# A transposed expert stage with its weights in a ring of four entries: a cross-attention and top-2 mixture block on one Trainium2 core

## The chip, the core and the metric

The kernel runs on one core of a Trainium2 chip. The metric is device time in microseconds (us), the median of three runs. Engines are named as the profile names them: PE is TensorE's matmul, PEld its weight load, DVE VectorE, ACT ScalarE, POOL GpSimd, SP SyncE; SPq is the instruction queue of SP, which issues the copies (DMAs). All data are float32.

## The reference, cut to what matters

`x` and `ctx_1024` are 128 x 64 tokens of 128 values, 8192 tokens in all, which is 64 tiles of 128 tokens.

```
x = x + tanh(g_xattn) * attention(layernorm(x), ctx)      # 16 heads of 8, rotary positions
xt = layernorm(x)                                         # [8192, 128]
logits = xt @ gate_w.T + gate_b                           # 8 experts
top_v, top_i = top_k(logits, 2)
h0 = xt @ w0[e].T + b0[e] ;  h1 = xt @ w1[e].T + b1[e]    # 256 hidden values each
out_e = (h0 * silu(h1)) @ w2[e].T + b2[e]
x = x + tanh(g_ffn) * sum over the two experts of softmax(top_v) * out_e
```

## The kernel before

Three stages follow one another.

The first stage (about 0 to 387 us of the span) goes over the 64 tiles in a software pipeline: attention, second norm, gate, top two experts. POOL scatters every token twice, by indirect copies (L848), into `rows_by_expert` in DRAM, where each expert has its own region. A row holds 128 normed values, its softmax weight and its home slot. During this stage SP also loads the weights of all experts into SBUF (`w01`, `b01`, `w2`, `b2`; the biases are spread over 128 partitions), four copies per expert. At its end DVE makes a list of 136 blocks of 128 rows: for each block where its rows start (`blk_row_i`), and for each lap of eight blocks one word that holds the eight expert numbers (`lap_experts_i`).

The second, the expert stage (about 410 to 655 us), goes over the 136 blocks, in laps of eight; each engine has its own written-out order of steps, and in step k it works on block k minus a lag (`ROWS_T, META, HIDDEN, GLU, ACT_T, RESULT = 0, 1, 1, 2, 3, 4`). For one block: SP loads the rows (L479); PE turns them (transpose, L664), ACT copies them out of PSUM (L785); PE multiplies with the rows as the stationary operand and 512 weight columns moving (L681); DVE adds the bias over 512 columns (L1181); ACT applies silu to 256 (L798); DVE multiplies (L1176); PE turns the product in two transposes (L672), ACT copies it (L790); PE makes the result with two matmuls of 128 columns (L697); DVE adds `b2` (L1195); ACT scales by the row's weight (L802); POOL scatters the result (L921). DVE also copies the home slot and the weight out of the rows (L1168, L1169). The rows have a ring of eight buffers, and SP's only wait ahead of the copy for block j is for `weight_done` of block j - 8:

```
for k in range(quad, quad + 4):
    if again:
        sp.wait_ge(weight_done, 8 * lap + k - 7)
    sp.dma_start(rows[:, k, :], rows_dram[bass.ds(at[k - quad], P), :]).then_inc(r_in[k], 16)
```

SP reads the start addresses from SBUF in groups of four (`listed`, L373), each with a check of its bounds. PE and DVE read the lap words in the same way and take the expert numbers out of them with register arithmetic; their loop body is two laps long, the others' too.

The third stage (655 to 697 us) reads the two results of each token back, adds them and stores the output.

Of the kernel before, what the change touches and what calls it, by code (L numbers as in the profile page):

```python
# [50 lines left out]
ROWS_T, META, HIDDEN, GLU, ACT_T, RESULT = 0, 1, 1, 2, 3, 4  # L51
BLOCK_DRAIN = 4
# [33 lines left out]
def block_steps(engine, lap):  # L86


    def pair(ii, count):
        words = lap(ii, 8, ahead=True)  # L90
        lap(ii + 1, count, words)

    pair(0, 8)
    with engine.Fori(1, BLOCKS // 16) as jj:
        pair(2 * jj, 8)
    pair(BLOCKS // 8 - 1, BLOCK_DRAIN)

# [9 lines left out]

assert BLOCKS // 8 % 2 == 1


def flamingo_block(nc, a, out):
    with ExitStack() as ctx:
# [7 lines left out]
        rows_dram = nc.dram_tensor("rows_by_expert", [E * REGION + P, ROW], F32, kind="Internal").ap()  # L120
        result_dram = nc.dram_tensor("results_by_slot", [2 * TOKENS, D], F32, kind="Internal").ap()
# [33 lines left out]
        w01 = sb("w01", [P, E * 2 * H])  # L155
        b01 = sb("b01", [P, E * 2 * H])
        w2 = sb("w2_sb", [P, E * 2 * D])
        b2 = sb("b2_sb", [P, E * D])
# [62 lines left out]
        place_value = sb("place_value", [P, 8])  # L221
        digits = sb("digits", [P, BLOCKS])
        lap_experts = sb("lap_experts", [P, BLOCKS // 8])
        lap_experts_i = sb("lap_experts_i", [P, BLOCKS // 8 + 1], I32)
        blk_row_i = sb("blk_row_i", [P, BLOCKS], I32)

# [3 lines left out]
        hid = sb("hid", [P, 2, 2 * H])  # L230
        silu = sb("silu", [P, 2, H])
        act_sb = sb("act_sb", [P, 2, H])
# [97 lines left out]
        h_done = sem("hidden_done")  # L330
        hb_done = sem("hidden_biased")
        silu_done = sem("silu_done")
        act_done = sem("act_done")
        at_done = sem("act_turned")
        at_ready = sem("act_t_ready")
# [11 lines left out]
        W_LOADS = 2  # L347
# [23 lines left out]
        def listed(engine, table, first, count, most):  # L371

            return list(nc.values_load_multi_w_load_instructions(  # L373
                table[0:1, bass.ds(first, count)], engines=(engine,), min_val=0, max_val=most)[1])

        def lap_word(engine, ii):

            return listed(engine, lap_experts_i, ii + 1, 1, E ** 8 - 1)[0]

        def last_and_this_lap(engine, ii):  # L380
            if isinstance(ii, int) and ii == 0:
                return None, lap_word(engine, ii)
            return listed(engine, lap_experts_i, ii, 2, E ** 8 - 1)

        def experts_near(words):

            before_lap, now = words

            def expert(i):
                word = now if i >= 0 else before_lap  # L390
                return word // E ** (i % 8) % E
            return expert


        @program.sync
        def _(sp):
# [3 lines left out]
            def load_expert(e, part):  # L400

                if part == 0:
                    sp.dma_start(w01[:, bass.ts(e, 2 * H)], a["w01"][:, bass.ts(e, 2 * H)]).then_inc(w_in2, 16)
                elif part == 1:
                    sp.dma_start(w2[:, bass.ts(e, 2 * D)], a["w2"][:, bass.ts(e, 2 * D)]).then_inc(w_in2, 16)
                elif part == 2:
                    sp.dma_start(b01[:, bass.ts(e, 2 * H)], wide(a["b01"][bass.ts(e, 2 * H)], P)).then_inc(w_in2, 16)
                elif part == 3:
                    sp.dma_start(b2[:, bass.ts(e, D)], wide(a["b2"][bass.ts(e, D)], P)).then_inc(w_in2, 16)
# [34 lines left out]
            for part in range(4):  # L444
                load_expert(0, part)
# [15 lines left out]
            sp.dma_start(rows_dram[E * REGION:E * REGION + P, :], pad_rows[:]).then_inc(pads, 16)  # L461
            sp.wait_ge(pad_ready, 1)
# [5 lines left out]
            sp.wait_ge(list_ready, 2)  # L468
# [4 lines left out]
            def load_blocks(lap, again):  # L473
                for quad in (0, 4):
                    at = listed(mybir.EngineType.SP, blk_row_i, 8 * lap + quad, 4, E * REGION)
                    for k in range(quad, quad + 4):
                        if again:
                            sp.wait_ge(weight_done, 8 * lap + k - 7)
                        sp.dma_start(rows[:, k, :], rows_dram[bass.ds(at[k - quad], P), :]).then_inc(r_in[k], 16)  # L479
# [34 lines left out]
        def _(pe):  # L514
# [4 lines left out]
            pe.wait_ge(setup_done, 1)  # L519

# [133 lines left out]

            pe.wait_ge(w_in2, 64 * E)
            pe.wait_ge(list_ready, 2)

            def block_step(ii, k, expert, hidden_at):
                if block_runs(ii, k, ROWS_T):
                    j = block(ii, k, ROWS_T)  # L660
                    pe.wait_ge(r_in[k], 16 * ii + 16)
                    if block_runs(ii, k, ROWS_T + 2):
                        pe.wait_ge(rt_ready, j - 1)
                    nc.tensor.transpose(ps[:, 2 + k % 2, 0:P], rows[:, k, 0:D], ident[:]).then_inc(rt_done, 1)  # L664
                if block_runs(ii, k, ACT_T):
                    j = block(ii, k, ACT_T)
                    r = (k - ACT_T) % 2
                    pe.wait_ge(act_done, j + 1)
                    if block_runs(ii, k, ACT_T + 2):
                        pe.wait_ge(at_ready, j - 1)  # L670
                    for c in range(2):
                        last = nc.tensor.transpose(ps[:, 4 + r, c * P:(c + 1) * P],  # L672
                                                   act_sb[:, r, c * P:(c + 1) * P], ident[:])
                    last.then_inc(at_done, 1)
                if block_runs(ii, k, HIDDEN):
                    j = block(ii, k, HIDDEN)
                    r = (k - HIDDEN) % 2
                    pe.wait_ge(rt_ready, j + 1)
                    if block_runs(ii, k, HIDDEN + 2):
                        pe.wait_ge(hb_done, j - 1)  # L680
                    nc.tensor.matmul(ps[:, r, :], rows_t[:, r, :], w01[:, bass.ds(hidden_at, 2 * H)],  # L681
                                     start=True, stop=True).then_inc(h_done, 1)


                result_at = next_at = None
                if block_runs(ii, k, RESULT):
                    result_at = nc.snap(expert(k - RESULT) * (2 * D), engines=[mybir.EngineType.PE])
                if k < 7 and block_runs(ii, k + 1, HIDDEN):
                    next_at = nc.snap(expert(k + 1 - HIDDEN) * (2 * H), engines=[mybir.EngineType.PE])
                if block_runs(ii, k, RESULT):  # L690
                    j = block(ii, k, RESULT)
                    r = (k - RESULT) % 2
                    pe.wait_ge(at_ready, j + 1)
# [7 lines left out]
                return next_at  # L701

            def lap(ii, count, words=None, ahead=False):
                words = words or last_and_this_lap(mybir.EngineType.PE, ii)
                expert, next_words = experts_near(words), (words[1], None)
                hidden_at = expert(-HIDDEN) * (2 * H) if block_runs(ii, 0, HIDDEN) else None
                for k in range(count):
                    hidden_at = block_step(ii, k, expert, hidden_at)
                    if ahead and k == 4 and block_runs(ii, 8, ROWS_T):
                        next_words = (words[1], lap_word(mybir.EngineType.PE, ii + 1))  # L710
                return next_words
# [5 lines left out]
        def _(act):  # L717
# [7 lines left out]
            act.wait_ge(setup_done, 1)  # L725

# [54 lines left out]
            def block_step(ii, k):  # L781
                if block_runs(ii, k, ROWS_T):
                    j = block(ii, k, ROWS_T)
                    act.wait_ge(rt_done, j + 1)
                    nc.scalar.copy(rows_t[:, k % 2, :], ps[:, 2 + k % 2, 0:P]).then_inc(rt_ready, 1)  # L785
                if block_runs(ii, k, ACT_T):
                    j = block(ii, k, ACT_T)
                    r = (k - ACT_T) % 2
                    act.wait_ge(at_done, j + 1)
                    nc.scalar.copy(act_t[:, r].rearrange("p c t -> p (c t)"),  # L790
                                   ps[:, 4 + r, 0:2 * P]).then_inc(at_ready, 1)
                if block_runs(ii, k, HIDDEN):
                    j = block(ii, k, HIDDEN)
                    r = (k - HIDDEN) % 2
                    act.wait_ge(hb_done, j + 1)
# [9 lines left out]
            def lap(ii, count, words=None, ahead=False):  # L805
# [7 lines left out]
        def _(pool):  # L813
# [112 lines left out]
            def lap(ii, count, words=None, ahead=False):  # L926
# [340 lines left out]
```

## Time and profile before

| what | us |
|---|---|
| three runs | 698.08, 699.09 (median), 699.85 |
| the profiled execution, its own time | 698.65 |
| its span (first to last instruction) | 696.9 |
| PE busy over the span | 575.9 (83%) |
| DVE, ACT, POOL busy | 559.3, 450.3, 448.9 |

The profile is of one execution. A row of the groups of instructions names line, engine and operation, the tiles (output <- input), the shape, and behind "|" busy time, mean duration and the idle time in front of it with what ended it. Matmul records overlap, so their starts tell the pace, not their durations. In the timeline a row with x4 stands for four instructions from the first start to the last end. The granted clock is TensorE's, where 1.00 is 2.4 GHz and 0.50 is 1.2 GHz.

### The profile page before, as it was taken

Reading aid. Unit: us, or ns where it says so; the run is one execution under the profiler, and the core shown is the slowest. Engines: PE = TensorE matmul, PEld = TensorE weight load, DVE = VectorE, ACT = ScalarE, POOL = GpSimd, SP = SyncE. Lnnn points to the kernel's source line nnn. Section 1 sums busy time; section 2 is a strip of 40 time slices with the busy share of each in tenths; the row PEclk is TensorE's granted clock in tenths of the full one; section 3 lists DMA queues with packets and bytes.
Section 4 is the critical chain, followed back from the end, with each engine's and each line's share of the span. In section 5 each row is a group of like instructions: output and inputs, shape, how many; then the busy total and the mean of one; then the engine's idle time right before and its main releaser. Section 6 shows DMA issues by size and latency. Waiting matters only on the chain.

```text
span 696.9 us, 22937 instructions
## 1 busy us (share of the span) xinstructions
PE 575.9 (83%) x5834; PEld 408.8 (59%) x5835; DVE 559.3 (80%) x1872; ACT 450.3 (65%) x1214; POOL 448.9 (64%) x643
## 2 busy tenths in 40 slices
PE   0789999999999999999983039999999999999400
PEld 0457777677777777777752016667666676666200
DVE  6579999999999999999982618878787887888342
ACT  1468888888888888888883016666666666666300
POOL 5533377878878787888877624555555555556465
PEclk9999999999999999999995559999999999999855
DMA  3221223313223232221110222222222222222299
GB/s 95 86 81 54 71 67 86 88 58 100 65 84 83 60 109 63 70 69 51 40 38 31 69 54 78 74 81 72 76 77 72 74 76 75 78 68 64 85 337 315
DMA packets 71904, 58.75 MB, mean 84 GB/s; under 512 B 13980, under 2 KB 63519, under 8 KB 71856
## 3 DMA queue, kind: packets, MB, share of 16 engines
q1 hardware_dynamic: 63152, 41.16, 21.2%
q0 software_dynamic: 8448, 16.93, 7.1%
q8 instruction: 23, 0.38, 0.2%
q14 instruction: 25, 0.20, 0.1%
q10 hardware_dynamic: 256, 0.07, 0.1%
HBM read 32.21 MB, written 22.23 MB: 78 GB/s over the span
## 4 chain that ended last, share of the span: by engine, by line
PE 57%; DVE 14%; issue 10%; POOL 7%; DMA 5%; SPq 4%; ACT 2%; DVEq 1%; ACTq 1%; POOLq 0%
PE ps L681 16%; PE ps L697 8%; PE ps L611 5%; PE ps L537 5%; PE ps L551 5%; PE ps L672 4%; POOL rows_by_expert L848 3%; DVE peak L1020 3%; DMA k_bd<-results_by_slot 3%; PE ps L595 3%; PE ps L664 2%; SPq L432 2%; PE ps L584 2%; DVE probs L1027 2%; PE ps L631 1%
## 5 line engine op out<-in xcount | busy, mean ns | idle before, releaser
L921 POOL DMA_INDIRECT results_by_slot<-yw,home_i x136 | 133.7, 983 | 115.5 <-issue 66.9
L848 POOL DMA_INDIRECT rows_by_expert<-routed,place_i x128 | 126.5, 988 | 37.0 <-issue 33.0
L681 PE MATMUL ps<-w,rows_t 128*128 x272 | 144.5, 613 | 0.0
L697 PEld LDWEIGHTS ps<-w_sb,act_t 128*128 128x128 f32 x544 | 81.8, 191 | 64.4 <-issue 61.9
L798 ACT ACTIVATE silu<-hid 128x256 f32<-128x256 f32 x136 | 56.6, 416 | 81.1 <-DVE hid L1181 76.1
L1181 DVE TENSOR_TENSOR hid<-ps,b 128x512 f32<-128x512 f32 x136 | 93.9, 691 | 7.4 <-PE ps L681 2.7
L733 ACT COPY probs_t<-ps 128x512 f32<-128x512 f32 x128 | 68.9, 589 | 31.0 <-PE ps L551 30.9
L551 PEld LDWEIGHTS ps<-ident,probs 128*128 128x128 f32 x512 | 54.7, 141 | 54.7 <-issue 35.5
L697 PE MATMUL ps<-w_sb,act_t 128*128 x544 | 82.9, 275 | 0.3 <-ACT act_t L790 0.3
L1020 DVE TENSOR_REDUCE peak<-ps 128x16 f32<-128x1024 f32 x64 | 77.5, 1212 | 3.4 <-PE ps L537 3.3
L1027 DVE TENSOR_TENSOR probs<-ps,peak 128x1024 f32<-128x1024 f32 x64 | 78.4, 1224 | 0.2
L537 PE MATMUL ps<-k_bd,q_rot 64*64 64x512 f32 x512 | 69.7, 613 | 8.0 <-DVE probs L1027 4.4
L611 PE MATMUL ps<-turned,kq_by_dim 128*128 128x256 f32 x256 | 74.0, 412 | 2.4 <-ACT turned L737 1.8
L1176 DVE TENSOR_TENSOR act_sb<-hid,silu 128x256 f32<-128x256 f32 x136 | 57.9, 426 | 20.2 <-ACT silu L798 14.8
L771 ACT ACTIVATE probs<-probs 128x512 f32<-128x512 f32 x128 | 72.9, 618 | 1.2 <-DVE probs L1027 0.8
L551 PE MATMUL ps<-ident,probs 128*128 128x128 f32 x512 | 70.3, 280 | 2.4 <-ACT probs L771 2.3
L664 PE MATMUL ps<-ident,rows 128*128 128x128 f32 x136 | 38.0, 280 | 32.3 <-DMA rows<-rows_by_expert 26.1
L802 ACT ACTIVATE yw<-y_sb,weight 128x128 f32<-128x128 f32 x136 | 52.6, 387 | 1.5 <-DVE y_sb L1195 1.4
L672 PE MATMUL ps<-ident,act_sb 128*128 128x128 f32 x272 | 52.9, 276 | 0.6 <-DVE act_sb L1176 0.5
L999 DVE TENSOR_TENSOR rope_mul<-ps,by_dim 128x512 f32<-128x512 f32 x64 | 44.1, 689 | 11.5 <-PE ps L611 9.3
L737 ACT COPY turned<-ps 128x512 f32<-128x512 f32 x75 | 45.2, 603 | 12.1 <-PE ps L565 8.5
L611 PEld LDWEIGHTS ps<-turned,kq_by_dim 128*128 128x128 f32 x256 | 44.4, 193 | 12.4 <-issue 1.7
(139 smaller groups left out, 1214.9 us busy)
## 6 DMA issues: line engine op xcount, KB each, us to landing
rows<-rows_by_expert SPq DMA_DIRECT2D x136, 65.0 KB, 1.8
k_bd<-results_by_slot SPq DMA_DIRECT2D x16, 512.0 KB, 5.1
x_sb<-in_x SPq DMA_DIRECT2D x64, 64.0 KB, 2.4
ctx_in<-in_ctx SPq DMA_DIRECT2D x64, 64.0 KB, 2.1
k_bd<-k_rot SPq DMA_DIRECT2D x256, 16.0 KB
out<-x_sb SPq DMA_DIRECT2D x16, 256.0 KB, 4.4
results_by_slot<-yw,home_i POOLq DMA_INDIRECT x136
w<-in_w SPq DMA_DIRECT2D x8, 256.0 KB
```

The lines of the kernel that those rows point to most:

```text
L537: last = nc.tensor.matmul(score_ps[64 * b:64 * b + 64, u, :], q_rot[rows_u, n, 2 * h + b, :], k_bd[rows_u, n, :, P * h + 64 * b:P * h + 64 ...
L551: last = nc.tensor.transpose(pt_ps[:, u, j * P:(j + 1) * P], probs[:, r, u, 2 * j:2 * j + 2, :].rearrange("p h k -> p (h k)"), ident[:])
L611: last = nc.tensor.matmul(proj_ps[:, 256 * turn:256 * turn + 256], w[:, turn, :], turned[:, r:r + 2, src, :], start=True, stop=True)
L672: last = nc.tensor.transpose(ps[:, 4 + r, c * P:(c + 1) * P], act_sb[:, r, c * P:(c + 1) * P], ident[:])
L681: nc.tensor.matmul(ps[:, r, :], rows_t[:, r, :], w01[:, bass.ds(hidden_at, 2 * H)], start=True, stop=True).then_inc(h_done, 1)
L697: last = nc.tensor.matmul(ps[:, 6 + r, 0:D], act_t[:, r, c, :], w2[:, bass.ds(result_at + c * D, D)], start=(c == 0), stop=(c == 1))
L771: nc.scalar.activation(v, v, ACT.Exp, scale=SCALE).then_inc(exp_done, 1)
L848: nc.gpsimd.indirect_dma_start(out=rows_dram, out_offset=bass.IndirectOffsetOnAxis(ap=place_i[:, r, slot:slot + 1], axis=0), in_=routed[:, ...
L921: nc.gpsimd.indirect_dma_start(out=result_dram, out_offset=bass.IndirectOffsetOnAxis(ap=home_i[:, r, :], axis=0), in_=yw[:, r, :], in_offs ...
L1020: nc.vector.tensor_reduce(peak[:, r], v, AX.X, ALU.max).then_inc(peak_done, 1)
L1027: nc.vector.tensor_tensor(probs[:, r], v, peak[:, r].unsqueeze(3).to_broadcast([P, 2, 8, S]), ALU.subtract).then_inc(shifted, 1)
L1181: nc.vector.tensor_tensor(hid[:, r, :], ps[:, r, :], b01[:, bass.ds(hidden_at, 2 * H)], ALU.add).then_inc(hb_done, 1)
```

## The change

The expert stage is turned: the weights become the stationary operand, and the turned rows move (128 columns), so that the hidden values come out already transposed. The two transposes of the product and ACT's copy of them go. Biases become one value per partition and are put in by ACT's silu (its `bias` operand) and by DVE's `scalar_tensor_tensor`, which take their operands straight from PSUM; DVE's add over 512 columns goes. The h1 half is computed first, and has a semaphore of its own.

The weights no longer stay in SBUF. In the first stage SP copies them from DRAM to `weights_by_expert` in DRAM, 900 values a row (three copies per expert instead of four; the bias columns are made by one transpose, one ACT copy and one more copy). In the expert stage SP loads an entry of 128 x 900 values (461 KB) into a ring `wall` of four, for each block in turn; the copy is skipped (`cond`) where block j - 4 had the same expert, since the entry then already holds it. Ahead of the entry for block j, SP waits for `yb_done` of block j - 4. The list holds one number per block (16 x row start + 2 x expert + new), read eight at a time without bounds checks. The registers of PE and DVE for expert numbers go, and the loop body is one lap. The lag of RESULT is 3 instead of 4.

```
-ROWS_T, META, HIDDEN, GLU, ACT_T, RESULT = 0, 1, 1, 2, 3, 4
-BLOCK_DRAIN = 4
+ROWS_T, META, HIDDEN, GLU, RESULT = 0, 1, 1, 2, 3
+BLOCK_DRAIN = 3
+WALL = 2 * H + 2 * D + D + 4
...
+        wall_dram = nc.dram_tensor("weights_by_expert", [E * P, WALL], F32, kind="Internal").ap()
+        wall = sb("wall", [P, 4, WALL])
...
+            sp.dma_start(b01_rows[:], a["b01"].rearrange("(r p) -> r p", p=P)).then_inc(w_in, 16)
...
-            for part in range(4):
+            for part in range(3):
                 load_expert(0, part)
...
+            sp.wait_ge(b_cols_done, 1)
+            sp.dma_start(wall_dram.rearrange("(e p) c -> p e c", p=P)[:, :, 2 * H + 3 * D:WALL],
+                         b01_cols[:].rearrange("p (e c) -> p e c", c=4)).then_inc(w_in2, 16)
...
             def load_blocks(lap, again):
...
+                code = listed(mybir.EngineType.SP, blk_row_i, 8 * lap, 8, 16 * E * REGION + 15,
+                              "the list is made from counts of rows on the chip, 128 to a block, clamped to the last expert")
+                for k in range(8):
+                    if again:
+                        sp.wait_ge(weight_done, 8 * lap + k - 7)
+                    sp.dma_start(rows[:, k, :], rows_dram[bass.ds(code[k] // 16, P), :]).then_inc(r_in[k], 16)
+                    if again or k >= 4:
+                        sp.wait_ge(yb_done, 8 * lap + k - 3)
+                    sp.dma_start(wall[:, k % 4, :], wall_dram[bass.ds(code[k] // 2 % 8 * P, P), :],
+                                 cond=code[k] % 2).then_inc(wall_in[k % 4], 16)
```

PE's step, with the rows' transpose first as before:

```
                 if block_runs(ii, k, RESULT):
...
+                    q = (k - RESULT) % 4
+                    pe.wait_ge(act_done, j + 1)
...
                     for c in range(2):
                         last = nc.tensor.matmul(ps[:, 6 + r, 0:D], act_t[:, r, c, :],
-                                                w2[:, bass.ds(result_at + c * D, D)], start=(c == 0), stop=(c == 1))
+                                                wall[:, q, 2 * H + c * D:2 * H + (c + 1) * D],
+                                                start=(c == 0), stop=(c == 1))
                     last.then_inc(y_done, 1)
+                if block_runs(ii, k, HIDDEN):
...
+                    pe.wait_ge(rt_ready, j + 1)
+                    pe.wait_ge(wall_in[q], 16 * (2 * ii + (k - HIDDEN) // 4) + 16)
+                    if block_runs(ii, k, HIDDEN + 2):
+                        pe.wait_ge(act_done, j - 1)
+                    for w, done in ((1, h1_done), (0, h0_done)):
+                        for c in range(2):
+                            last = nc.tensor.matmul(ps[:, 2 * r + w, c * P:(c + 1) * P],
+                                                    wall[:, q, w * H + c * P:w * H + (c + 1) * P],
+                                                    rows_t[:, r, :], start=True, stop=True)
+                        last.then_inc(done, 1)
```

ACT and DVE:

```
-                    nc.scalar.activation(silu[:, r, :], hid[:, r, H:2 * H], ACT.Silu).then_inc(silu_done, 1)
+                    for c in range(2):
+                        nc.scalar.activation(silu[:, r, c, :], ps[:, 2 * r + 1, c * P:(c + 1) * P], ACT.Silu,
+                                             bias=wall[:, (k - HIDDEN) % 4, WALL - 2 + c:WALL - 1 + c] if c == 0 else
+                                             wall[:, (k - HIDDEN) % 4, WALL - 1:WALL]).then_inc(silu_done, 1)
...
-                    nc.vector.tensor_tensor(act_sb[:, r, :], hid[:, r, 0:H], silu[:, r, :], ALU.mult).then_inc(act_done, 1)
...
+                    dve.wait_ge(h0_done, j + 1)
+                    dve.wait_ge(silu_done, 2 * j + 2)
...
+                    for c in range(2):
+                        last = nc.vector.scalar_tensor_tensor(
+                            act_t[:, r, c, :], ps[:, 2 * r, c * P:(c + 1) * P], wall[:, (k - GLU) % 4, WALL - 4 + c:WALL - 3 + c],
+                            silu[:, r, c, :], ALU.add, ALU.mult)
+                    last.then_inc(act_done, 1)
```

## Rows read from the trace of the kernel before

**Rows 1.** The page: busy us (share of the span) and instructions of each engine.

```profile
PE 575.9 (83%) x5834; PEld 408.8 (59%) x5835; DVE 559.3 (80%) x1872; ACT 450.3 (65%) x1214; POOL 448.9 (64%) x643
```

**Rows 2.** Stretches: bounds, length, busy PE, PEld, DVE, ACT, POOL, granted clock, DMA share, GB/s.

```profile
361.00:364.00 3.00, 2.45 (x50) 1.73 (x46) 1.98 (x15) 2.71 (x7) 2.59 (x4) 1.00 0.13 44
364.00:367.00 3.00, 1.26 (x9) 0.96 (x10) 1.28 (x9) 1.53 (x3) 1.75 (x4) 0.90 0.03 5
468.00:496.00 28.00, 27.12 (x146) 18.74 (x144) 23.07 (x80) 18.34 (x65) 15.71 (x16) 1.00 0.28 77
660.00:697.00 37.00, 0.00 (x0) 0.00 (x0) 12.71 (x16) 0.00 (x0) 20.79 (x16) 0.50 0.95 330
```

**Rows 3.** The chain that ended last: start, length, what; around one loop boundary.

```profile
464.76 0.86 PE ps L681 x2
465.62 0.45 PE ps L697 x4
466.07 0.92 issue
...
467.62 0.97 PE ps L681 x2
...
495.61 0.97 PE ps L681 x2
```

**Rows 4.** Timeline of one block, PE and DVE: start, us, engine, line, operation.

```profile
509.94 0.61 PE L697 MATMUL ps<-w_sb,act_t 128*128 x4
510.38 0.27 PE L664 MATMUL ps<-ident,rows 128*128 128x128 f32 x1
510.49 0.38 PE L672 MATMUL ps<-ident,act_sb 128*128 128x128 f32 x2
510.71 1.05 PE L681 MATMUL ps<-w,rows_t 128*128 x2
```

**Rows 5.** The expert stage's groups of instructions: busy us, mean ns, idle before them.

```profile
L802 ACT ACTIVATE yw<-y_sb,weight 128x128 f32<-128x128 f32 x136 | 52.6, 387 | 1.5 <-DVE y_sb L1195 1.4
L785 ACT COPY rows_t<-ps 128x128 f32<-128x128 f32 x136 | 33.3, 245 | 28.0 <-PE ps L664 27.6
```

**Rows 6.** Instructions of one source line: duration in ns min/median/max, first and last start.

```profile
L664 PE MATMUL ps<-ident,rows x136: 269/273/477, 411.9 to 646.1; 128*128 128x128 f32 x136
L479 SPq DMA_DIRECT2D rows<-rows_by_expert x136: 332/333/518, 410.1 to 636.0; - x136
DMA to landing us min/median/max: 1.7/1.8/1.9
```

**Rows 7.** Timeline of SP's queue: consecutive copies for the rows, and DVE's releasing copy.

```profile
411.18 0.33 SPq L479 DMA_DIRECT2D rows<-rows_by_expert  x1
411.70 0.33 SPq L479 DMA_DIRECT2D rows<-rows_by_expert  x1
...
501.08 0.14 DVE L1169 COPY weight<-rows 128x1 f32<-128x1 f32 x1
501.39 0.33 SPq L479 DMA_DIRECT2D rows<-rows_by_expert  x1
```

**Rows 8.** Line 373 on SP's queue at a loop boundary (426.3 to 428.95 us).

```profile
L373 SPq FUSED_REGOPS  x4: 147/150/157, 427.6 to 428.4; - x4
L373 SPq TENSOR_LOAD <-blk_row_i x1: 421/421/421, 427.1 to 427.1; - x1
```

**Rows 9.** Timeline: SP's copy before that boundary; PE, DVE and POOL in the drain.

```profile
426.21 0.33 SPq L479 DMA_DIRECT2D rows<-rows_by_expert  x1
652.18 0.71 PE L697 MATMUL ps<-w_sb,act_t 128*128 x4 [0.30 <-ACT act_t L790]
653.02 0.29 DVE L1195 TENSOR_TENSOR y_sb<-ps,b_sb 128x128 f32<-128x128 f32 x1 [0.71 <-PE ps L697]
655.33 0.98 POOL L921 DMA_INDIRECT results_by_slot<-yw,home_i  x1 [0.30 <-issue]
```

**Rows 10.** DMA issues by line: KB each, median us from issue to landing.

```profile
by_row<-in_by_row SPq DMA_DIRECT2D x1, 456.5 KB, 3.1
alike<-in_alike SPq DMA_DIRECT2D x1, 69.0 KB, 3.4
```

More of the change, by code:

```diff
@@ L86, in block_steps @@
 def block_steps(engine, lap):
[L89 to L96, printed above, removed]
+    lap(0, 8)
+    with engine.Fori(1, BLOCKS // 8) as ii:
+        lap(ii, 8)
+    lap(BLOCKS // 8, BLOCK_DRAIN)
 def block(ii, k, lag):
@@ L329, in flamingo_block @@
         rt_ready = sem("rows_t_ready")
-        h_done = sem("hidden_done")
-        hb_done = sem("hidden_biased")
+        wall_in = [sem(f"expert_in{i}") for i in range(4)]
+        b_turned = sem("bias_columns_turned")
+        b_cols_done = sem("bias_columns_copied")
+        h1_done = sem("hidden1_done")
+        h0_done = sem("hidden0_done")
         silu_done = sem("silu_done")
-        act_done = sem("act_done")
-        at_done = sem("act_turned")
-        at_ready = sem("act_t_ready")
+        act_done = sem("act_t_ready")
         y_done = sem("y_done")
@@ L369, in all_counted, with listed @@
             return values
-        def listed(engine, table, first, count, most):
+        def listed(engine, table, first, count, most, safe=None):
             return list(nc.values_load_multi_w_load_instructions(
[L374 to L392, printed above, removed]
+                table[0:1, bass.ds(first, count)], engines=(engine,), min_val=0, max_val=most,
+                skip_runtime_bounds_check_because=safe)[1])
         @program.sync
@@ L663, in block_step @@
                         pe.wait_ge(rt_ready, j - 1)
[L664 to L689, printed above, removed]
+                    nc.tensor.transpose(ps[:, 4 + k % 2, 0:P], rows[:, k, 0:D], ident[:]).then_inc(rt_done, 1)
                 if block_runs(ii, k, RESULT):
@@ L697, in block_step, with lap @@
                         last = nc.tensor.matmul(ps[:, 6 + r, 0:D], act_t[:, r, c, :],
-                                                w2[:, bass.ds(result_at + c * D, D)], start=(c == 0), stop=(c == 1))
+                                                wall[:, q, 2 * H + c * D:2 * H + (c + 1) * D],
+                                                start=(c == 0), stop=(c == 1))
                     last.then_inc(y_done, 1)
[L701 to L706, printed above, removed]
+                if block_runs(ii, k, HIDDEN):
+                    j = block(ii, k, HIDDEN)
+                    r = (k - HIDDEN) % 2
+                    q = (k - HIDDEN) % 4
+                    pe.wait_ge(rt_ready, j + 1)
[8 more added lines that the diff above has]
+                        last.then_inc(done, 1)
+            def lap(ii, count):
                 for k in range(count):
[L708 to L711, printed above, removed]
+                    block_step(ii, k)
             block_steps(pe, lap)
@@ L725, in _ @@
             act.wait_ge(setup_done, 1)
+            act.wait_ge(b_turned, 1)
+            nc.scalar.copy(b01_cols[:], ps[:, 0, 0:4 * E]).then_inc(b_cols_done, 1)
             def step(ii, k):
@@ L784, in block_step @@
                     act.wait_ge(rt_done, j + 1)
[L785 to L791, printed above, removed]
+                    if block_runs(ii, k, ROWS_T + 2):
+                        act.wait_ge(h0_done, j - 1)
+                    nc.scalar.copy(rows_t[:, k % 2, :], ps[:, 4 + k % 2, 0:P]).then_inc(rt_ready, 1)
                 if block_runs(ii, k, HIDDEN):
@@ L803, in block_step, with lap @@
                                          scale=weight[:, (k - RESULT) % 8, :]).then_inc(yw_done, 1)
-            def lap(ii, count, words=None, ahead=False):
+            def lap(ii, count):
                 for k in range(count):
@@ L924, in block_step, with lap @@
                         oob_is_err=False).then_inc(y_out[r], 16)
-            def lap(ii, count, words=None, ahead=False):
+            def lap(ii, count):
                 for k in range(count):
@@ L1194, in block_step, with lap @@
                         dve.wait_ge(yw_done, j - 1)
[L1195 removed]
+                    nc.vector.tensor_tensor(y[:, (k - RESULT) % 2, :], ps[:, 6 + (k - RESULT) % 2, 0:D],
+                                            wall[:, (k - RESULT) % 4, 2 * H + 2 * D:2 * H + 3 * D],
                                             ALU.add).then_inc(yb_done, 1)
[L1198 to L1203 removed]
+            def lap(ii, count):
                 for k in range(count):
[L1205 to L1208 removed]
+                    block_step(ii, k)
             block_steps(dve, lap)
```

99 lines of the change are left out of this document (29 added, 70 removed).

## The prediction, made before the changed kernel was run

> **What bounds the kernel now.** I read the page first: PE is busy for 83% of the span, more than any other engine [rows 1]. Then the chain that ended last: from 413 to 633 us it lies almost wholly on PE; between two loop boundaries PE never stops [rows 3]. The timeline of one block gives the pace: L697 holds 0.44 (509.94 to 510.38), L664 0.11, the two transposes of L672 0.22 [rows 4], L681 undisturbed 0.86 [rows 3], together 1.63. PE is busy for 27.12 of 28.00 us, at 2.4 GHz [rows 2]. Sixteen blocks take 495.61 - 467.62 = 28.0 us, 1.75 each; what is over 16 x 1.63 = 26.1 is the boundary of the two-lap loop, where the chain shows PE's queue with 0.92 us of nothing but issue [rows 3], and small stumbles over register arithmetic. From the first to the last transpose of a block (L664) it is 646.1 - 411.9 = 234.2 us for 135 steps [rows 6]. That is what the change has to beat: 1.735 us a step. The rows aren't waited for: their copy is issued up to seven blocks ahead.
>
> **What PE gains.** The change takes out the two transposes, 0.22 us a block. The hidden product has the same 512 columns in another shape: four matmuls of 128 instead of one of 512. L697 shows that shape, two matmuls with their weight loads in 0.44 us, so four cost 0.88 against 0.86. PE's block falls to 0.11 + 0.44 + 0.88 = 1.43 us. ACT would do a copy of 0.245, two silus of 128 values with a per-partition operand and the scaling, both like L802 at 0.387 [rows 5]: 0.245 + 3 x 0.387 = 1.41 us if nothing overlapped, less if it does. DVE loses its longest instruction and does about 1.1 us (two PSUM operations and the add at 0.29 each [rows 9], two small copies). If PE set the pace, the stage would be some 20 to 27 us shorter.
>
> **What the change puts in front of it.** SP's queue is in order, and per block it now holds: copy of rows(j); wait for yb_done of block j - 4; copy of entry(j), or its skip; copy of rows(j + 1). So rows(j + 1) can't be issued before block j - 4 has its biased result. The wait is not "two blocks ahead" for the rows, but a loop. PE's step starts with the transpose T and waits there for the rows; behind T in the same step stands RESULT with a lag of three. So block j - 4's result comes in step j - 1, and its end allows T(j + 1): two steps have to hold this chain, from T(j - 1) to T(j + 1):
> - T, 0.11 [rows 4]
> - RESULT's two matmuls from a stop to the end of DVE's add of b2: 652.18 to 653.02 + 0.29 [rows 9] = 1.13
> - from the end of the releasing DVE instruction to the start of SP's copy: 501.39 - (501.08 + 0.14) = 0.17 [rows 7]
> - register work for the entry's address and condition: the expert number is divided, masked and multiplied out of the code. The rows' present arithmetic is hidden in the 0.17; a fused group of register operations takes up to 0.15 [rows 8]. I take 0.10, bounds 0.05 and 0.40
> - the entry's copy to the start of the next rows' copy: 411.70 - 411.18 = 0.52 when it is sent, 0.33 of it the copy instruction itself [rows 6, 7]. For most blocks the copy is skipped, and no row shows a skipped copy. Bounds: 0.19 (no instruction at all) and 0.52 (as dear as a sent one). I take the middle, 0.36, since the instruction is still there and must still raise its semaphore, but makes no descriptors; both ends go into the range
> - the copy of the rows to the first matmul on them: 411.9 - 410.1 for the first block, 1.8 from issue to landing at the median, 1.7 to 1.9 [rows 6]; I take 1.83.
>
> Sum 0.11 + 1.13 + 0.17 + 0.10 + 0.36 + 1.83 = 3.70, and 0.05 for dividing the rows' own start out of the code: 3.75 us for two steps, 1.88 us a step. PE needs 1.43 of it and would wait for the rows in nearly every step. With the bounds it is 0.11 + 1.13 + 0.17 + 0.05 + 0.19 + 1.7 = 3.35 (1.68 a step) to 0.11 + 1.13 + 0.17 + 0.40 + 0.52 + 1.9 + 0.15 = 4.38 (2.19).
>
> The Trainium skill ("DMA: Bandwidth & Descriptors", section "Anatomy of one DMA") puts a copy's fixed cost at about 2.0 us, most of it the receipt of the last write, plus bytes over 436 GB/s. As an estimate from that page the 66.6 KB of rows would take 2.15 us, 0.3 more than the row shows, and the stage would be about 68 x 0.3 = 20 us longer still, 772 us in all. The trace has the same copy at 1.8, and I keep to the row; the page's point, that the fixed part can't be hurried and has to be overlapped, is what this loop breaks.
>
> **The lap boundary.** SP reads the next lap's eight numbers between entry(8L - 1) and rows(8L), now in that loop. Before, with seven blocks of lead, it cost nothing. The old boundary: the copy at 426.21 ends at 426.54; the load from SBUF starts at 427.1 (loop arithmetic and branch) and takes 0.42 [rows 8, 9]. Four groups of checks from 427.6 to 428.5 go. So rows(8L) would start at about 427.7 and not 0.19 after the copy's end: 1.0 us more for each lap. If eight numbers need two loads, 1.4; below, 0.8. One chain of every second step takes the whole delay and doesn't win it back, since T(8L + 2) hangs on T(8L). A lap is then 4 x 3.75 + 1.0 = 16.0 us against 14.0, and the span from first to last T is 16 x 16.0 + 7 x 1.88 = 269.2 us, 35 more than 234.2.
>
> **New entries.** Eight experts fill four entries once each: 32 copies of 461 KB, 28 of them in the course of the stage. The rows behind such a copy wait for it. Near rows: 456.5 KB takes 3.1 us, 1.3 more than rows; a copy of 69 KB right behind it takes 3.4, 1.6 more [rows 10]. Part of it is passed already when the rows are issued 0.5 us later. I take 1.1 per copy, and with the full 0.52 instead of 0.36, 1.3 us for each; two steps share it, as the chain is of two steps: 28 x 0.65 = 18 us. Bounds 5 (28 x 0.17, only the issue) and 28 x 1.0 = 28. The bandwidth is there: four entries and the other traffic are 2.4 MB in some 9 us, 265 GB/s, against 330 in the last stage [rows 2]. On the order of copies the Trainium skill ("DMA: Bandwidth & Descriptors", section "Queues, rings and completion order") says that each DMA engine takes a queue's descriptors in ring order; by that the rows lie wholly behind the entry (the dearer bound), and the 3.4 us of `alike` speak for it.
>
> **The rest.** First stage: one SP copy fewer per lap and 256 KB less each, one copy, one transpose and one ACT copy more in the set-up, beside DVE's tables that the first tile waits for; 0, bounds -3 and +2. The 1024 small writes of bias columns are issued ahead of SP's wait for the end of the first stage (`pad_ready`), which covers them; without that cover they would cost about one copy like the rows', 1.8 us. Start of the expert stage: no checks for the first numbers (-0.8), but the first product waits for entry(0), issued 0.5 after rows(0), 3.1 us long: +1 in all. The drain from the last T to the last scatter, 655.33 - 646.1 = 9.2 us [rows 6, 9], loses a step: -1.5. DVE's list has one operation more, under POOL's last scatters: 0.
>
> Sum against the profiled execution, 698.65 us (span 696.9 and 1.75 around it): 698.65 + 35.0 + 18 + 1 - 1.5 = 751.2. The median of the runs, 699.09, is 0.4 above the profiled one: 752 us.
>
> **Rivals.**
> - *Faster: the rows come in time.* If copies were issued early enough, PE sets the pace with 1.43 and about 1 us per lap: 135 x 1.43 + 16 x 1.0 = 209, with the rest as above 673 us. For it: every engine has room. Against it: T(j + 1) would need the chain of 3.75 within 2.86; even the lower bound is 3.35. It decides if SP's order isn't as I read it. 0.05.
> - *Lower bounds together.* Skips cost nothing, and new entries only their issue: lap 4 x 3.35 + 0.8 = 14.2, span 16 x 14.2 + 7 x 1.68 = 239.0; 698.65 + 4.8 + 5 - 0.5 + 0.4 = 708. With the chain at 3.55 in place of 3.75 and the rest as forecast it is 738. As low as 720 or below: 0.09.
> - *PE's clock falls.* PE is busy for 1.43 of (269 + 18) / 135 = 2.13 us on average, 67%, with holes of 0.5 to 2 us, where it was 97% over such a stretch. The trace: in 361 to 364 us PE was busy for 82% at 1.00; in the next 3 us, busy for 42%, the mean granted clock was 0.90 [rows 2], so it began to fall. At 1.2 GHz PE's block is 2 x 1.43 = 2.86 and PE is the bound: 135 x 2.86 + 16 = 402, 168 more than before: 867 us if it holds throughout; half the time, about 810. 67% is nearer to 82 than to 42: 0.08.
> - *Upper bounds.* Skip as dear as a copy and register work of 0.4: 4 x 4.38 + 1.4 = 18.9 a lap, span 16 x 18.9 + 7 x 2.19 = 317.7, 83.5 more, and 28 for the entries: 810 us. Halfway from 752 it is 781. Beyond that: 0.07.
>
> **Chances.** The forecast with its own range of 720 to 781 holds 0.71, lower bounds 0.09, rows in time 0.05, clock 0.08, beyond halfway to the upper bounds 0.07. The range 709 to 790 leaves out about 0.18. A difference of 0.3% (2.1 us) is about what a measurement of this kernel can tell from none: faster 0.06 (the first rival and 0.01 of the second), same 0.01, slower 0.93.
>
> **What would show it.** In the profile after: T (the transpose in front, with its weight load) idle for the DMA of the rows in nearly every block, together 40 us or more; steps in pairs of about 3.75 us; a wait of SP for DVE's b2 add in most blocks; a longer step every eighth; PE busy for about 65 to 70% of the stage at 1.00; a rows copy of about 3 us where an entry was sent. Wrong would be: PE without a stop between laps (first rival), matmuls twice as long in mid-stage (clock), or steps of 1.8 whose wait ends with ACT or DVE, which would put the loop elsewhere. If skipped copies have no record or one far under 0.3 us, the 0.36 was too dear.

## The result, and the profile after

The changed kernel takes 767.4 us (median of 4 runs, 766.5 to 769.6) beside 699.5 us for the kernel before on the same chip (698.1 to 700.6): ratio 1.098, interval 1.095 to 1.101. It is slower by 68 us. The forecast was 752 us, with a range of 709 to 790. The sign and the loop that causes it came out as forecast; the size was 15 us short. The profiled execution took 766.96 us, with a span of 765.2.

First the page of the changed kernel: busy us and share of each engine, then the shares of the chain that ended last, and below them lines of its answer by groups of instructions in the expert stage (395 to 735 us), with the idle time in front of each group and what ended it. L644 is T, the transpose in front of a step; L653 is RESULT; L667 the turned product.

```profile
PE 575.0 (75%) x6379; PEld 457.3 (60%) x6379; DVE 502.4 (66%) x1863; ACT 451.5 (59%) x1215; POOL 449.0 (59%) x643
...
PE 33%; DMA 23%; DVE 13%; issue 12%; SPq 10%; POOL 5%; ACT 1%; DVEq 1%; ACTq 1%; POOLq 0%
...
L667 PE MATMUL ps<-rows_t,wall 128*128 128x128 f32 x1088 | 148.3, 281 | 0.0
...
L644 PE MATMUL ps<-ident,rows 128*128 128x128 f32 x136 | 44.8, 329 | 100.9 <-DMA rows<-rows_by_expert 99.3
```

PE's busy time is the same as before, 575.0 against 575.9 us [rows 1], spread over 68 us more. All of its new idle time stands in front of one instruction, T, and ends with the DMA of the rows: 99.3 us. Some 25 us of that is the wait for the first block. Before, L664, the same transpose, was fed seven blocks ahead. The chain, which lay on PE from end to end of this stage [rows 3], now goes round through DMA, DVE and SP's queue.

Next the stretches of the changed kernel (columns as in [rows 2]): the stage from its first to its last T, one lap without new entries, and 9.5 us in which entries were sent.

```profile
411.90:715.80 303.90, 228.33 (x1736) 205.18 (x1736) 136.55 (x670) 155.27 (x536) 128.48 (x131) 0.97 0.37 106
502.00:518.00 16.00, 13.29 (x104) 11.88 (x104) 7.99 (x40) 9.28 (x32) 7.85 (x8) 1.00 0.23 62
536.00:545.50 9.50, 5.86 (x47) 5.10 (x45) 3.85 (x20) 4.45 (x15) 2.95 (x3) 1.00 0.70 214
```

PE is busy for 75% of the stage, at a granted clock of 0.97 over all and of 1.00 in both later stretches, which is 2.4 GHz. The stage begins at 0.50 (1.2 GHz), as before the change. Behind new entries the clock falls to it three times more, for some 3 us each; the first lines are stretches inside the three, the others the transposes T in front, with the hole before each in brackets:

```profile
439.50:442.50 3.00, 2.95 (x13) 2.66 (x13) 0.50 (x3) 1.13 (x4) 0.25 (x1) 0.50 0.55 193
682.00:685.00 3.00, 3.00 (x16) 3.00 (x15) 1.02 (x5) 1.49 (x6) 0.98 (x1) 0.50 0.09 22
699.00:702.00 3.00, 3.00 (x15) 3.00 (x15) 0.42 (x3) 1.09 (x4) 0.00 (x0) 0.50 0.34 123
...
439.42 0.47 PE L644 MATMUL ps<-ident,rows 128*128 128x128 f32 x1 [2.00 <-DMA rows<-rows_by_expert]
...
680.45 0.33 PE L644 MATMUL ps<-ident,rows 128*128 128x128 f32 x1 [1.79 <-DMA rows<-rows_by_expert]
...
698.78 0.46 PE L644 MATMUL ps<-ident,rows 128*128 128x128 f32 x1 [2.40 <-DMA rows<-rows_by_expert]
```

From first to last T it is now 303.8 us (411.95 to 715.79) where it was 234.2 [rows 6]: 69.6 us more. The drain gave 2.3 us back, and the first stage ends where it ended: first T at 411.95 and 411.9.

Then the chain of the changed kernel over a lap and the beginning of the next (start, length, what; small pieces left out). Read it as a loop: T, RESULT, DVE's add of b2, SP's register work and its copy instruction for the entry (L460), the arithmetic for the rows (L457), the transfer of the rows, T.

```profile
506.05 0.33 PE ps L644
506.38 0.47 PE ps L653 x4
506.87 0.30 DVE y_sb L1146
507.19 0.29 SPq L460
...
507.67 0.08 SPq L460
507.80 0.10 SPq L457
507.99 1.85 DMA rows<-rows_by_expert
509.89 0.33 PE ps L644
...
513.63 0.33 PE ps L644
...
514.45 0.30 DVE y_sb L1146
...
515.25 0.08 SPq L460
...
515.72 0.52 SPq L364
516.35 0.10 SPq L457
516.55 1.78 DMA rows<-rows_by_expert
...
518.45 0.32 PE ps L644
```

PE's product (L667), the instruction that fills PE most, isn't in this part of the chain; it has 2.6% of it from 420 to 715 us. One round takes two steps, 3.84 us here (506.05 to 509.89). The lap boundary stands in another round: 4.82 us (513.63 to 518.45), with the load of eight numbers (L364, 0.52) between entry and rows.

SP's queue of the changed kernel: what it waited for (us in total, times, longest), and the duration in ns (min/median/max) of the entry's copy instruction and of the register work in front of it.

```profile
SPq L460 <- DVE y_sb L1146: 111.3, 118, 3.8
...
L460 SPq FUSED_REGOPS  x272: 42/164/298, 410.5 to 715.1; - x136
L460 SPq DMA_DIRECT2D wall<-weights_by_expert x136: 84/84/360, 410.9 to 715.2; - x136
```

A skipped copy isn't free and isn't as dear as a sent one: 84 ns against some 333.

### The profile page after: what moved, and what is told of

Its sections match the earlier page's. It is cut to its first block, busy times and chain, and to the rows that moved or that the text cites. A ratio compares the mean times of both kernels' runs of the same rounds, so it can differ in the third digit from the quotient of the medians.

```text
span 765.2 us, 23436 instructions
## 1 busy us (share of the span) xinstructions
PE 575.0 (75%) x6379; PEld 457.3 (60%) x6379; DVE 502.4 (66%) x1863; ACT 451.5 (59%) x1215; POOL 449.0 (59%) x643
## 4 chain that ended last, share of the span: by engine, by line
PE 33%; DMA 23%; DVE 13%; issue 12%; SPq 10%; POOL 5%; ACT 1%; DVEq 1%; ACTq 1%; POOLq 0%
DMA rows<-rows_by_expert 18%; PE ps L595 5%; PE ps L521 5%; PE ps L535 5%; PE ps L653 5%; SPq L460 4%; DMA k_bd<-results_by_slot 3%; PE ps L644 3%; DVE peak L982 3%; PE ps L579 3%; POOL rows_by_expert L812 2%; DVE y_sb L1146 2%; SPq L406 2%; PE ps L568 2%; DVE probs L989 2%
## 5 line engine op out<-in xcount | busy, mean ns | idle before, releaser
L667 PE MATMUL ps<-rows_t,wall 128*128 128x128 f32 x1088 | 148.3, 281 | 0.0
L1137 DVE SCALAR_TENSOR_TENSOR act_t<-ps,wall,silu 128x128 f32<-128x128 f32 x272 | 82.9, 346 | 88.9 <-ACT silu L760 80.1
L667 PEld LDWEIGHTS ps<-rows_t,wall 128*128 128x128 f32 x1088 | 137.0, 198 | 0.0
L760 ACT ACTIVATE silu<-ps,wall 128x128 f32<-128x128 f32 x272 | 84.9, 363 | 85.1 <-PE ps L667 83.9
L644 PE MATMUL ps<-ident,rows 128*128 128x128 f32 x136 | 44.8, 329 | 100.9 <-DMA rows<-rows_by_expert 99.3
L644 PEld LDWEIGHTS ps<-ident,rows 128*128 128x128 f32 x136 | 19.5, 143 | 122.9 <-DMA rows<-rows_by_expert 97.1
L752 ACT COPY rows_t<-ps 128x128 f32<-128x128 f32 x136 | 36.0, 265 | 91.0 <-PE ps L644 90.0
L1146 DVE TENSOR_TENSOR y_sb<-ps,wall 128x128 f32<-128x128 f32 x136 | 39.4, 290 | 73.8 <-PE ps L653 72.5
L653 PE MATMUL ps<-wall,act_t 128*128 128x128 f32 x544 | 86.9, 283 | 0.5 <-DVE act_t L1137 0.5
L653 PEld LDWEIGHTS ps<-wall,act_t 128*128 128x128 f32 x544 | 72.7, 194 | 2.0 <-DVE act_t L1137 0.7
```

The lines of the kernel that those rows point to most:

```text
L644: nc.tensor.transpose(ps[:, 4 + k % 2, 0:P], rows[:, k, 0:D], ident[:]).then_inc(rt_done, 1)
L667: last = nc.tensor.matmul(ps[:, 2 * r + w, c * P:(c + 1) * P], wall[:, q, w * H + c * P:w * H + (c + 1) * P], rows_t[:, r, :], start=True, ...
L760: nc.scalar.activation(silu[:, r, c, :], ps[:, 2 * r + 1, c * P:(c + 1) * P], ACT.Silu, bias=wall[:, (k - HIDDEN) % 4, WALL - 2 + c:WALL - ...
L1137: last = nc.vector.scalar_tensor_tensor(act_t[:, r, c, :], ps[:, 2 * r, c * P:(c + 1) * P], wall[:, (k - GLU) % 4, WALL - 4 + c:WALL - 3 + c],
```

## The experiments

All were timed against the kernel before. The diffs are cut to the lines that matter. The theory: SP's order makes a loop over two steps, because rows(j + 1) can't be issued before block j - 4 has its result. The rivals: the change's other parts (turned matmuls, two silus, the skip, the new entries' bytes) cost the time.

### The rows out of the loop: three blocks ahead, and one

In short form, not the kernel's own lines:

```diff
-                    rows(j);  wait yb_done of j - 4;  entry(j)
+                    rows(j + AHEAD);  wait yb_done of j - 4;  entry(j)
+            # AHEAD = 3 or 1; a lap reads its numbers in two groups of eight
```

> The changed kernel, but SP issues the rows of block j + 3 ahead of the wait and the entry of block j (in place of the rows of block j). Loop theory (the rows' copy stands behind a wait for the result of four blocks earlier, and T waits for it): T hardly waits for rows any more, PE sets the pace with about 1.45 us a step and 1 us a lap, 12.6 us a lap instead of 16.5; with the new entries at their old cost of 25 us the time is 767 - 66 = 701, range 690 to 715. Rival 1 (the loss is the entries themselves, their copies and their skips): 760 or more. Rival 2 (the turned stage is slower by its own engines' order): 755 or more, and T's wait turns into waits for ACT or DVE.

Measured, three ahead: 715.2 us, ratio 1.023 (1.021 to 1.025). So 52 of the 68 us go with the order of two copies on one queue; the same bytes, entries and matmuls are left. Against the rivals this decides for the loop. But it isn't the 701 that I expected. A group, two stretches and the timeline of this kernel around a change of expert (L683 is the product, L461 the entry's copy, L456 the rows'; the last line has its idle time in brackets):

```profile
L683 PE MATMUL ps<-rows_t,wall 128*128 128x128 f32 x1088 | 152.1, 284 | 43.8 <-DMA wall<-weights_by_expert 33.5 <-issue 9.5 <-ACT rows_t L768 0.7
...
519.00:523.00 4.00, 2.44 (x11) 2.44 (x12) 0.16 (x1) 1.03 (x4) 0.00 (x0) 0.53 0.94 314
523.00:526.00 3.00, 3.00 (x16) 3.00 (x15) 1.25 (x7) 1.33 (x5) 0.98 (x1) 0.50 0.39 94
...
512.60 0.08 SPq L461 DMA_DIRECT2D wall<-weights_by_expert  x1
515.89 0.33 SPq L456 DMA_DIRECT2D rows<-rows_by_expert  x1
516.82 0.34 SPq L461 DMA_DIRECT2D wall<-weights_by_expert  x1
...
520.57 2.07 PE L683 MATMUL ps<-rows_t,wall 128*128 128x128 f32 x8 [4.64 <-DMA wall<-weights_by_expert]
```

With the rows in time, the next wait is that for the entry: 33.5 us in front of the product. At this lap boundary SP spends 3.3 us (512.60 to 515.89) on reading its two groups of numbers, and only then sends the entry; the product starts 3.75 us after the entry's issue, and PE has stood for 4.64 us. After that hole PE goes on at 1.2 GHz: the eight matmuls of the product take 2.07 us, the same ones 1.06 a step earlier, at a granted clock of 0.50 to 0.53. In this kernel the clock falls three times within the stage, each time behind a hole in front of the product (4.64, 4.55 and 2.29 us). So my 701 left out that an entry in a ring of four has little lead of its own. Laps without new entries take 12.86 us (502.34 to 515.20), with every step at 1.45 but one.

> As e1, but the rows go only one block further ahead (block j + 1 ahead of the entry of block j). Loop theory: the chain of 3.9 us now has three steps to lie in, 1.3 a step, so PE's 1.43 sets the pace within a lap; the reading of the numbers at the lap boundary (now two groups of eight, 1.5 us) still shows in part: 700 to 720, a little above e1. Rival 1 and rival 2: within 10 us of the changed kernel (767).

Measured, one ahead: 733.0 us, ratio 1.049 (1.044 to 1.054), above the 700 to 720 expected. Its T still waits 55 us for the rows (the first block's 25 among them) and its product 15 us for entries. One block of lead is enough for the loop alone: in the lap from 508.62 to 522.93, without new entries, the first step takes 4.09 us, the second 1.52 and the six others 1.45 each. That the rest comes from SP's reads of numbers at lap boundaries (that first step) and from entries ahead of the rows in the ring is argued from where the waits stand, not tested. Part of it is the clock, which, after the start of the stage, is at 1.2 GHz in five stretches, about 24 us in all; what that costs wasn't separated.

### No new entries

```diff
-            nc.vector.tensor_tensor(blk_new[:, 4:], blk_em[:, 4:], blk_em[:, 0:BLOCKS - 4], ALU.not_equal).then_inc(lst, 1)
+            nc.vector.tensor_tensor(blk_new[:, 4:], blk_em[:, 4:], blk_em[:, 4:], ALU.not_equal).then_inc(lst, 1)
```

> The changed kernel, but after the first four no entry is sent again (the flag 'new' is zero from block 4 on; all blocks then compute with expert 0's weights, that part of the computation is left out). Order, waits and skipped copies stay. Loop theory: laps stay at 16.5 us, only the 28 late entries' cost goes, 25 us: 742. Rival 1: 700 or less, most of the loss goes. Rival 2: 760 to 767.

Measured: 743.7 us, ratio 1.065 (1.062 to 1.067). The entries' 28 copies cost 767.4 - 743.7 = 23.7 us, 0.85 each; the other 44 us stay without them. The 23.7 hold the three falls of the clock too, since this kernel has none (granted clock 1.00 from 420 to 699 us). They are the small part: in the changed kernel the laps with four new entries and no fall take 19.74, 19.91 and 19.63 us (from 534.96, 554.70 and 624.35) beside some 16.5, 0.8 us an entry. Where a copy is sent, the changed kernel's chain shows the rows behind it (L460 now 0.33, and 3.81 for the rows where 1.8 is usual; two entries had gone out, at 562.15 and 564.24):

```profile
564.24 0.33 SPq L460
...
564.82 3.81 DMA rows<-rows_by_expert
...
568.67 0.33 PE ps L644
```

### The loop alone, in the kernel before

```diff
-                        if again:
-                            sp.wait_ge(weight_done, 8 * lap + k - 7)
+                        if again or k >= 6:
+                            sp.wait_ge(yb_done, 8 * lap + k - 5)
```

> The kernel before, with one wait exchanged in SP's loop: rows(j) wait for the result of block j - 6 with b2 added (yb_done) instead of the weight of block j - 8. This puts the loop alone on the old stage, also over two steps: T to RESULT's end 1.63 + 0.17, DVE's add 0.3, SP 0.17, copy 1.83, 4.1 us for two steps, and both readings of four numbers (1.4 and 2.1 us) in each lap: 19.9 us a lap against 14.0, 699 + 100 = 799, range 765 to 810. Rival 1 and rival 2: no change, 699.

Measured: 780.6 us, ratio 1.115 (1.112 to 1.118). Nothing of the change is in this kernel but the dependence: rows after a result, two steps round. It alone makes the old stage 81 us slower, in pairs of 4.7 us, though 18 us below my 799. Here SP's wait and the chain, one round of the loop (L479 is the rows' copy, L1195 the add of b2):

```profile
SPq L479 <- DVE y_sb L1195: 184.2, 124, 6.8
...
500.39 0.28 DVE y_sb L1195
...
500.83 1.84 DMA rows<-rows_by_expert
...
502.71 0.33 PE ps L664
...
504.98 0.29 DVE y_sb L1195
```

### The register work ahead of the wait

```diff
+                    at = nc.snap(code[k] // 2 % 8 * P, engines=[mybir.EngineType.SP])
+                    new = nc.snap(code[k] % 2, engines=[mybir.EngineType.SP])
                     if again or k >= 4:
                         sp.wait_ge(yb_done, 8 * lap + k - 3)
```

> The changed kernel, but SP works out the entry's row and its condition ahead of the wait for the result, where it idles; what is left behind the wait is half of the register instructions. Loop theory: every instruction that leaves the loop shortens two steps by its time. The chain of the changed kernel shows 0.48 us from the end of DVE's add to the entry's copy; if 0.15 to 0.3 of it goes, 68 pairs give 10 to 20 us: 748 to 757. Rival 1 and rival 2: 767.

Measured: 748.0 us, ratio 1.071 (1.069 to 1.074), 19.4 us below the changed kernel. The chain of this kernel has 0.26 us from the end of the add to the entry's copy (L462), where the changed one has 0.50:

```profile
509.36 0.30 DVE y_sb L1148
...
509.68 0.14 SPq L462
...
509.92 0.08 SPq L462
```

68 rounds by 0.24 are 16 us; a lap without new entries takes some 15.5 us instead of 16.5, 17 us over the 17 laps. The rest isn't accounted for; the clock falls once in this kernel's stage instead of three times. It shows that SP's register work between the wait and the rows is in the loop.

### A ring of eight

The rows stay where the change put them; only the wait looks back eight blocks, to a result that has long been there.

```diff
-        wall = sb("wall", [P, 4, WALL])
+        wall = sb("wall", [P, 8, WALL])
...
-                        sp.wait_ge(yb_done, 8 * lap + k - 3)
+                        sp.wait_ge(yb_done, 8 * lap + k - 7)
```

> The changed kernel with one size changed: a ring of eight entries instead of four, so that both copies of block j wait for block j - 8 only; SP's order is as in the change. Loop theory: the chain of 3.9 us has six steps to lie in and no longer binds, neither does the reading of the numbers; PE sets the pace with 1.45 a step and about 1.3 at a lap boundary, 12.9 a lap, 219 us for the laps. The price is 60 entries instead of 32: eight in a row bring 461 + 131 KB per block, at 330 GB/s 14.4 us for eight blocks, 1.5 to 3 us per change of expert and 5 at the start. In all 767 - 65 = 702, range 693 to 712. If the entries were the main loss (rival 1), it would be above 767, since nearly twice as many are sent.

Measured: 669.4 us, ratio 0.957 (0.955 to 0.958): 30 us faster than the kernel before, and the fastest of those that compute every block with its own expert. It even sends more copies: 64 instead of 32, since each of eight places is filled once per expert (the 60 that I expected was a miscount; this kernel's hardware DMA queue moved 68.59 MB, and that of the kernel below, which sends eight, 42.78). Chain and one stretch of this kernel:

```profile
471.32 0.11 PE ps L644
471.43 0.45 PE ps L653 x4
471.87 0.89 PE ps L667 x8
472.77 0.11 PE ps L644
...
470.00:516.00 46.00, 46.00 (x415) 46.00 (x415) 30.21 (x160) 33.91 (x128) 31.27 (x32) 1.00 0.54 170
```

The step is 0.11 + 0.45 + 0.89 = 1.45 us, and over 32 blocks, four lap boundaries among them, PE doesn't stop once. My 702 had two mistakes, both too dear: 1.3 us of PE for each lap boundary, most of which was really the reading and checking of numbers that this kernel doesn't do on PE, and the cost of entries.

> As e5, but after the first eight no entry is sent (all blocks compute with the first entries' weights; that part of the computation is left out). It shows the floor of the turned stage in this form: 219 us for the laps and 5 at the start, 688, range 682 to 696. The difference to e5 is the price of 52 entries when they are sent early; by bandwidth alone 10 to 20 us.

Here only the first eight entries are sent, so that blocks are computed with the wrong expert's weights. Measured: 662.8 us, ratio 0.948 (0.946 to 0.950), where I had 688. The 56 further entries (not 52) cost 6.6 us together, 0.12 each, against 0.85 in the ring of four: a copy of the same size costs a seventh where nothing waits behind it.

> The ring of eight (e5), but the entry is sent for every block, 136 copies of 461 KB: it measures what the entries cost by their bytes alone when they are sent early. 461 + 131 KB a block at 330 GB/s are 1.79 us a step against 1.45: 135 x 0.34 = 46 us above the version that sends none (663), 709, range 695 to 730. Rival 1 in the form 'the copies are dear wherever they stand, 0.9 us each': 663 + 128 x 0.9 = 778.

Measured: 685.2 us, ratio 0.981 (0.979 to 0.982), instead of 709. Even 136 entries, all sent, leave the ring of eight faster than the kernel before. Now the DMA engines are the bound:

```profile
450.00:550.00 100.00, 95.98 (x802) 90.86 (x802) 59.67 (x308) 67.38 (x246) 60.21 (x62) 1.00 1.01 363
```

DMA share 1.01 at 363 GB/s. 128 entries cost 22.4 us over the kernel that sends only eight, 0.17 each: the bytes by themselves were never the price.

### A ring of eight with a small entry

w2 and b2 stay in SBUF as before; the entry holds w1, b1 and the silu's columns, and PE and DVE read a word per lap with its experts again.

```diff
-WALL = 2 * H + 2 * D + D + 4
+WALL = 2 * H + 4
```

> As e5, but an entry holds only what must be stationary (w0, w1 and their bias columns, 516 values a row, 264 KB); w2 and b2 stay in SBUF for all experts, as before the change, and PE and DVE take their address from the lap words, with a loop body of two laps. The entries of a change then need 8 x (264 + 131) KB, 9.6 us at 330 GB/s, less than the 12.9 of a lap, so they should be hidden. Loop theory: 219 us for the laps, some 3 us at the start: 686, range 679 to 697, faster than the kernel before (699). If register work on PE or DVE costs as much as before (1.9 us per 16 blocks), it is within that range. Rival 2 (the turned stage itself is slower): 699 or more.

Measured: 673.9 us, ratio 0.964 (0.962 to 0.965), 4.5 us slower than the whole entry, and below the 686 expected. A smaller copy (264 KB instead of 461) brings nothing where the copy is hidden; PE's register work for the expert's address comes back (busy 44.87 of the 46.00 us that were full before):

```profile
470.00:516.00 46.00, 44.87 (x392) 43.67 (x390) 30.03 (x148) 32.86 (x122) 30.02 (x31) 1.00 0.47 132
```

## Why the prediction was right, and where its sizes were off

**The place of the bound: right.** T waits for the rows in 90 of 136 steps ("nearly every block" said too much: in the others PE's own step had used the time up), 99.3 us of idle time (40 or more was named), SP waits for the add of b2 118 times, every eighth step is longer, and PE runs at 1.00 but for the starting stretch and the three falls, with 75% busy (65 to 70% was named). The loop in the old kernel and the two ways out of it in the new one show the cause: the dependence alone makes the old kernel slow, and its removal takes 52 us (rows three ahead) or 98 us (ring of eight) off the new one.

**PE's step: right.** 1.43 forecast, 1.45 measured in the ring of eight. It matters only where the loop is gone.

**The loop's pair.** Forecast 3.75. The three pairs from 501.97 to 513.63 take 4.08, 3.84 and 3.74, on average 3.89:

| part | forecast | mean of three |
|---|---|---|
| T to the end of the add of b2 | 0.11 + 1.13 | 1.19 |
| end of the add to the entry's copy | 0.17 + 0.10 | 0.50 |
| entry's copy to rows' copy, skipped | 0.36 + 0.05 | 0.34 |
| rows' copy to T | 1.83 | 1.85 |

The term that was off is the register work: I took 0.10 out of 0.05 to 0.40, and 0.33 was there, near the upper bound. The row I read it from was one fused group of 0.15 [rows 8]; behind the wait lie one of 0.29, two small ones and the gaps between them. The skip's 0.36 was nearly right as a whole, by a wrong split: its record is 0.08, and the arithmetic for the rows takes 0.10 and not 0.05. As the prediction said, a record far under 0.3 means that the skip was taken too dear; what it was dear by stood in the terms beside it.

**The lap boundary: right.** From entry to rows 1.30 (515.25 to 516.55) instead of 0.33, so 0.97 more; forecast 1.0. A lap is 16.48 us instead of 16.0, all of it from the pairs: 17 x 0.48 = 8 us of the 15.

**New entries: too cheap.** 0.65 each was forecast, 0.85 measured (23.7 us over 28): another 6 us of the 15. The rows behind entries took up to 3.81 us. The order in the ring, which the prediction had as the dearer bound, comes nearer. The Trainium skill ("DMA: Bandwidth & Descriptors", section "Queues, rings and completion order") says that an engine consumes descriptors in ring order; the trace agrees, with rows at 3.81 behind two entries and 1.8 alone. How the 0.85 splits into waiting in the ring, the dearer copy instruction (0.33 for 0.08) and the falls of the clock isn't measured.

**The rest.** The first T stands where it stood, but the first lap, with the first four entries, is 1.5 us longer than a lap without new ones (18.0 and 16.5); +1 was forecast for the start. The drain gave 2.3 instead of 1.5, the first stage nothing.

**The page's estimate of 772.** The Trainium skill's fixed cost ("DMA: Bandwidth & Descriptors", section "Anatomy of one DMA") would have given 772 us, nearer to 767 than my 752. It is nearer by chance: the page gives that fit for copies issued by GpSimd, while the rows' copy is issued by SP; it took 1.85 us to T in the rounds above, as before, and what I lacked was on SP's queue and behind the new entries.

**The rivals.** *Rows in time* had its sum nearly right (673; the ring of eight takes 669), but by two terms that make up for each other: 209 us from first to last T with 16 for lap boundaries and none for entries, where 206.0 were measured, 196 for 135 steps of 1.45 and 10 for entries and the start. *PE's clock* did fall in the changed kernel, but for far less than this rival had: three stretches of some 3 us at 1.2 GHz, behind holes of 2.00, 1.79 and 2.40 us. The sum had no term for that. From the four steps at 680.45, with 8.71 us where the four at 591.29 took 7.81, one fall costs about 0.9 us (an estimate), 3 us of the 767 in all. *Lower* and *upper bounds together* weren't met.

## What to carry to other kernels

A queue that issues in order, as SP's here, ties each copy to every wait ahead of it: a wait that guards a buffer of one copy delays the prefetch of another. Follow the wait back to the step that ends it; if the round from there to the consumer is longer than the steps it spans, the round sets the pace, whatever the engines' load. Then take lead (a longer ring, or the urgent copy issued ahead of the wait) before bytes or instructions: four entries more in the ring turned +68 us into -30, and making the entry smaller brought nothing. The Trainium skill ("DMA: Bandwidth & Descriptors", section "Rules for kernel authors") says to issue a DMA early and to wait for it late, so that its fixed cost overlaps. The runs agree: with the rows issued three blocks ahead the time is 715.2 us instead of 767.4.

## What the hardware showed that was not expected

- A conditional copy that is skipped holds SP's queue for 0.084 us, a sent one for 0.333.
- Register work on SP behind a wait is not small: 0.29 us for one fused group and 0.50 for all until the copy. Put ahead of the wait it leaves 0.26.
- Eight numbers read from SBUF take SP 0.52 us where the read stands alone. The Trainium skill ("DMA: Bandwidth & Descriptors", section "Latency and other measured facts") puts the floor of a `tensor_load` at about 600 ns; the row is below that. Of the two reads in a row of the kernel with the rows three ahead, one takes 0.52 and the other 1.88 us (from 513.1 and 513.7); why isn't shown.
- A loop boundary of PE costs nothing where no register is loaded in it (46.00 of 46.00 us busy across four).
- The DMA engines moved 363 GB/s over 100 us, with PE busy for 96% beside them.
- PE's clock fell to 1.2 GHz behind holes of 2.00, 1.79 and 2.40 us in the changed kernel, and stayed at 2.4 GHz through one of 1.87 us there (564.30 to 566.17) and one of 2.72 us with the rows three ahead (435.72 to 438.44). The length of one hole doesn't tell which comes.
